# A graph layer on one core: two of eighty gathers fetched row by row instead of one of forty, with the evacuation and the staging moved to VectorE

## The diff under test

- A body of the loop now has twenty chunks, and there are 20 bodies. In all but the first body, two gathers of eighty (chunks 3 and 12, tile 3) are fetched by rows: 52 rows of each tile by SyncE, in seven parts between its edge loads, and 76 by ScalarE, in pieces of at most 28. That makes 38 such tiles instead of 39.
- The sources of these tiles are multiplied by 256 once, on VectorE, and stored as a table of byte offsets in DRAM. Each row is then addressed by its byte offset, where it was addressed by its node.
- ScalarE does only the row fetches in the loop. The copy out of PSUM and the staging are on VectorE.
- Nodes are finished in parts of 300, four groups of 75 a part, where it was 150 in two groups of 75. The loop therefore has 40 finishes where it had 80.
- The source indices are loaded for ten chunks at a time, where it was five.

```diff
-    ROW_U = 2
+    ROW_U = (3, 12)
-    ROW_HALF = P // 2
+    ROW_SP = 52
+    ROW_LOAD = 28
+    ROW_SPAN = 7
 ...
+            dve.wait_ge(row_src_in, 16)
+            dve.tensor_scalar(row_off[:, :, :], row_src[:, :, ROW_J::J], float(D * 4), None, ALU.mult
+                              ).then_inc(row_off_made, 1)
 ...
-        def fetch_rows(eng, kind, first, past, landed):
-            nodes_read = nc.values_load_multi_w_load_instructions(
-                row_idx[0:1, first:past], engines=[kind], min_val=0, max_val=N - 1,
+        def load_offsets(kind, r, first, past):
+            offsets = nc.values_load_multi_w_load_instructions(
+                row_at[r][0:1, first:past], engines=[kind], min_val=0, max_val=(N - 1) * D * 4,
                 skip_runtime_bounds_check_because="the sources are nodes")[1]
-            for p, node in zip(range(first, past), nodes_read):
-                eng.dma_start(comb[ROW_K][p:p + 1, ROW_J, 0:D], h_table[bass.ds(node, 1), :]).then_inc(landed, 16)
+            return dict(zip(range(first, past), offsets))
+
+        def fetch_rows(eng, offsets, r, first, past, landed):
+            slot = (U + ROW_U[r]) % RING
+            for p in range(first, past):
+                eng.dma_start(comb[slot][p:p + 1, ROW_J, 0:D].bitcast(mybir.dt.uint8),
+                              h_bytes[bass.ds(offsets[p], D * 4)].rearrange("(a b) -> a b", a=1)).then_inc(landed, 16)
 ...
+            def gather_body(i, with_rows):
+                for t in range(SB):
+                    k = t // 2
+                    if t % 2 == 0:
+                        pool.wait_ge(idx_in[k], 16 * i + 16)
+                    for u in range(t * U, (t + 1) * U):
+                        pool.wait_ge(turned, SC * i + (FIRST + u - (RING - 1)))
+                        gather((U + u) % RING, h_table, src_idx[k][:, u % (2 * U), :],
+                               ROW_J if with_rows and u in ROW_U else J)
 ...
-            def body(i, with_rows):
-                for u in range(RING):
-                    chunk(RING * i + (FIRST + u), FIRST + u)
-                    if with_rows and u in ROW_AT:
-                        ...
-                    if u % U == 2:
-                        ...
-                        stage((2 * i + u // U) * FIN, HALF)
+            def fetch_tile(i, r):
+                act.wait_ge(turned, SC * i + (FIRST + ROW_U[r] - RING + 1))
+                act.sem_inc(act_rows_begun, 1)
+                act.wait_ge(row_at_in[r], 16 * i)
+                act.sem_inc(act_rows_begun, 1)
+                for first in range(ROW_SP, P, ROW_LOAD):
+                    past = min(first + ROW_LOAD, P)
+                    offsets = load_offsets(mybir.EngineType.Activation, r, first, past)
+                    fetch_rows(act, offsets, r, first, past, rows_by_act[r])
+            with act.Fori(1, BODIES) as i:
+                for r in range(ROW_TILES):
+                    fetch_tile(i, r)
 ...
+            def evacuate(n, k):
+                dve.wait_ge(turned, n + 1)
+                dve.wait_ge(multiplied, n - 1)
+                dve.tensor_copy(comb_t[k % 2][:, :, :], ps_t[k % 2][:, :].rearrange("p (j e) -> p j e", j=J)
+                                ).then_inc(evacuated, 1)
+            def stage(f, n):
+                own = acc[:, :, bass.ds(f * FIN, FIN)].rearrange("q c (s p) -> q c s p", s=FS)
+                dve.wait_ge(added, n)
+                dve.wait_ge(deg_added, n)
+                dve.tensor_copy(groups_of_sums(sums, FP, FS), own).then_inc(staged, 1)
 ...
-            def body(i, first=False):
-                for u in range(RING):
-                    n, k = RING * i + (FIRST + u), FIRST + u
+            def body(i):
+                for u in range(SC):
+                    n, k = SC * i + (FIRST + u), FIRST + u
                     one_hot(n, k)
+                    evacuate(n, k)
+                    if u % (2 * U) == U + 2:
+                        stage(2 * i + u // (2 * U), n - 2)
                     message(n - 1, k - 1)
                     add_window(n - 2, k - 2)
-                    if u % U == 4:
-                        finish(2 * i + u // U, u // U, 1 if first else i + 1)
+                    if u % (2 * U) == U + 4:
+                        finish(2 * i + u // (2 * U), u // (2 * U), i + 1)
```

More of the change, by code:

```diff
@@ L33, in gnn_kernel, with row_parts @@
     FIRST = LAG * U
-    BODIES = (STEPS - LAG) // 2
-    assert LAG + 2 * BODIES == STEPS
+    SB = 4
+    SC = SB * U
+    BODIES = (STEPS - LAG) // SB
+    assert LAG + SB * BODIES == STEPS and SC % RING == 0 and LAG % 2 == 1 and SB % 2 == 0
     MIDDLE = BODIES // 2
     PAIRS = RAW // 2
-    ROW_U = 2
-    ROW_K = U + ROW_U
+    ROW_U = (3, 12)
+    ROW_TILES = len(ROW_U)
     ROW_J = J - 1
-    ROW_HALF = P // 2
[L45 to L49, removed]
+    ROW_SP = 52
+    ROW_LOAD = 28
+    ROW_SPAN = 7
+    ROW_BY_SP, ROW_BY_ACT = 16 * ROW_SP, 16 * (P - ROW_SP)
+    def row_parts(first, past):
+        parts = {}
+        for r, (u, to) in enumerate(((u, u + ROW_SPAN) for u in ROW_U)):
+            cuts = [first + 4 * (q * ((past - first) // 4) // (to - u)) for q in range(to - u + 1)]
+            loaded = first
+            for q in range(to - u):
+                at, end = (u + q) % SC, None
+                if cuts[q] == loaded:
+                    most = min(to - u, q + SC - at)
+                    loaded = end = max(c for c in cuts[q + 1:most + 1] if c - cuts[q] <= ROW_LOAD)
+                parts[at] = (r, cuts[q], cuts[q + 1], end)
+        return parts
+    SP_PARTS = row_parts(0, ROW_SP)
+    assert len(SP_PARTS) == ROW_SPAN * ROW_TILES and all((U + u) % RING not in (U - 1, RING - 1) for u in ROW_U)
     NK = N // P
@@ L57, in gnn_kernel @@
     assert 0 < REST <= P
-    FIN = 150
-    HALF = FIN // 2
+    STEP_FIN = 150
+    FIN = 2 * STEP_FIN
+    FS, FP = 4, 75
     NP = 125
-    LOOP_FIN = STEPS - LAG
+    LOOP_FIN = (STEPS - LAG) // 2
     EXTRA = (N - LOOP_FIN * FIN) // (2 * NP)
     G_FIN = N // (2 * NP)
-    assert LOOP_FIN * FIN + EXTRA * 2 * NP == N and G_FIN * 2 * NP == N and LOOP_FIN == 2 * BODIES
+    assert LOOP_FIN * FIN + EXTRA * 2 * NP == N and G_FIN * 2 * NP == N and LOOP_FIN == SB // 2 * BODIES and FS * FP == FIN
     C = D + 1
@@ L138, in gnn_kernel @@
         comb = [sb(f"comb{k}", [P, J, F]) for k in range(RING)]
-        src_idx = [sb(f"src_idx{k}", [P, U, J], i32) for k in range(2)]
-        row_idx = sb("row_idx", [1, P], i32)
+        first_idx = sb("first_idx", [P, LAG, U, J], i32)
+        src_idx = [sb(f"src_idx{k}", [P, 2 * U, J], i32) for k in range(2)]
+        row_src = sb("row_src", [BODIES, ROW_TILES, CHUNK], i32)
+        row_off = sb("row_off", [BODIES, ROW_TILES, P], i32)
+        row_at = [sb(f"row_at{r}", [1, P], i32) for r in range(ROW_TILES)]
         onehot = [sb(f"onehot{k}", [P, J, WIN]) for k in range(U)]
@@ L157, in gnn_kernel @@
         g_onehot = comb[1][0:GE, :, :].rearrange("p j f -> p (j f)")[:, 0:GN]
[L159 to L162, removed]
+        sums = sb("sums", [P, 2, FIN])
+        more_sums = [sums, sb("more_sums", [P, 2, FIN])]
+        x_part, h_part, res = ([sb(f"{name}{k}", [NP, FS * D]) for k in range(2)] for name in ("x_part", "h_part", "res"))
+        xh, upd = sb("xh", [NP, FS * D]), sb("upd", [NP, FS * D])
         assert EXTRA == 2
@@ L179, in gnn_kernel @@
         x_in = [sem(f"x_in{g}") for g in range(len(PIECES))]
+        first_idx_in = [sem(f"first_idx_in{s}") for s in range(LAG)]
         idx_in = [sem(f"idx_in{k}") for k in range(2)]
@@ L196, in gnn_kernel @@
         h_in = [sem(f"h_in{k}") for k in range(RING)]
-        row_idx_in, row_loads_begun = sem("row_idx_in"), sem("row_loads_begun")
-        act_rows_begun = sem("act_rows_begun")
-        rows_by_sp, rows_by_act = ([sem(f"rows_by_{name}{h}") for h in range(2)] for name in ("sp", "act"))
+        row_src_in, row_off_made, row_table_stored = sem("row_src_in"), sem("row_off_made"), sem("row_table_stored")
+        row_at_in = [sem(f"row_at_in{r}") for r in range(ROW_TILES)]
+        rows_by_sp, rows_by_act = ([sem(f"rows_by_{name}{r}") for r in range(ROW_TILES)] for name in ("sp", "act"))
+        sp_rows_begun, act_rows_begun = sem("sp_rows_begun"), sem("act_rows_begun")
         idx_loads_begun, gathers_begun = sem("idx_loads_begun"), sem("gathers_begun")
@@ L220, in gnn_kernel, with nodes_of, groups, groups_of_sums @@
         FLAG_MAX = 2 * P + 2 * TAIL + CHUNKS + 1
[L222 to L223 removed]
+        def nodes_of(tensor, first, p, s=2):
+            return tensor[bass.ds(first, s * p), :].rearrange("(s p) f -> p s f", s=s)
+        def groups(tile, p, s):
+            return tile[0:p, 0:s * D].rearrange("p (s f) -> p s f", s=s)
+        def groups_of_sums(tile, p, s):
+            return tile[:, :, 0:s * p].rearrange("q c (s p) -> q c s p", s=s)
         def after_loop(e):
             return LOOP_FIN * FIN + e * 2 * NP
[L228 to L230 removed]
+        def load_offsets(kind, r, first, past):
```

(192 more changed lines are left out.)

59 lines of the change are left out of this document (32 added, 27 removed).

## What the kernel has to compute

```python
h = maximum(layernorm(x), 0)
msg = relu(concatenate([h[src], edge], axis=1) @ W_pre + b_pre)   # 212500 x 128
z_sum = segment_sum(msg, dst)
deg = segment_sum(ones, dst)
z = z_sum / maximum(deg, 1)
g = relu(z @ W_up + b_up) + h
return x + where(deg > 0, g, h)
```

## Where the time went without the edit

| what | value |
|---|---|
| measured time | 2068.89 us (2067.76 to 2069.75) |
| the profiled execution: its own time, its span | 2070.14 us, 2068.3 us |
| busy: TensorE, VectorE, ScalarE, GpSimd | 1302.7, 961.3, 319.7, 1550.9 us |
| indirect gathers on GpSimd | 1581 from `h_table`, 40 from `x` |
| single-row DMAs | 2496 on SyncE's queue, 2496 on ScalarE's |
| chain that ended last | SPq 67%, issue 21%, GpSimd 5% |
| last gather of the loop begins | 2047.66 us |

### Profiler output for the unedited kernel

The page is one execution under the profiler, slowest core; times in us unless marked ns, Lnnn a source line. Parts: engine busy times, 40 slices in busy tenths (PEclk is TensorE's granted clock), DMA queues, the critical chain, the costliest instruction groups (busy, mean ns, idle before and its releaser), DMA issues.

```text
span 2068.3 us, 48986 instructions
## 1 busy us (share of the span) xinstructions
PE 1302.7 (63%) x8994; PEld 1233.5 (60%) x8994; DVE 961.3 (46%) x2750; ACT 319.7 (15%) x587; POOL 1550.9 (75%) x1630
## 2 busy tenths in 40 slices
PE   1855656666666666666656565666666666666666
PEld 0855556666565666656656555665656566656566
DVE  7834444444444444444445444444444444444444
ACT  6511111111111111111111111111111111111111
POOL 7777777777777777777777777777777777777774
PEclk9977787787878777787777877778787877787877
DMA  6323223332323232222323222223232322223221
GB/s 177 87 52 58 59 57 59 60 62 57 60 57 59 57 59 60 57 59 57 60 57 60 57 59 58 59 60 62 57 59 57 59 58 59 59 57 60 57 59 30
DMA packets 384518, 127.15 MB, mean 61 GB/s; under 512 B 357185, under 2 KB 357451, under 8 KB 384411
## 3 DMA queue, kind: packets, MB, share of 16 engines
q1 hardware_dynamic: 327598, 73.02, 16.7%
q0 software_dynamic: 51904, 53.23, 13.3%
q10 hardware_dynamic: 4992, 0.65, 0.2%
HBM read 120.32 MB, written 6.40 MB: 61 GB/s over the span
## 4 chain that ended last, share of the span: by engine, by line
SPq 67%; issue 21%; POOL 5%; DVE 2%; PE 2%; ACT 1%; DMA 1%; ACTq 1%; POOLq 0%; DVEq 0%
SPq L233 34%; SPq L229 13%; SPq L244 11%; POOL comb L409 5%; SPq L240 2%; SPq L310 2%; SPq L301 2%; SPq L302 1%; SPq L324 1%; ACT nodes L474 1%; DVE stats L707 1%; PE bank L589 1%; SPq L293 1%; ACTq L233 0%; PE bank L599 0%
## 5 line engine op out<-in xcount | busy, mean ns | idle before, releaser
L409 POOL DMA_INDIRECT comb<-h_table,src_idx x1581 | 1509.1, 955 | 483.9 <-issue 475.0
L589 PE MATMUL bank<-w_pre,comb_t 128*128 128x128 f32 x3320 | 571.5, 327 | 282.7 <-ACT comb_t L497 280.2
L819 DVE TENSOR_TENSOR msg<-bank,b_neg 128x512 f32<-128x512 f32 x415 | 286.3, 690 | 979.7 <-PE bank L589 958.9
L589 PEld LDWEIGHTS bank<-w_pre,comb_t 128*128 128x128 f32 x3320 | 512.0, 235 | 332.2 <-ACT comb_t L497 304.7
L599 PE MATMUL bank<-onehot,msg 128*128 128x64 f32 x3320 | 515.9, 310 | 0.6 <-DVE msg L819 0.6
L599 PEld LDWEIGHTS bank<-onehot,msg 128*128 128x128 f32 x3320 | 510.1, 234 | 1.4 <-DVE msg L819 1.3
L583 PE MATMUL bank<-ident,comb 128*128 128x128 f32 x1660 | 313.8, 323 | 305.3 <-DMA comb<-h_table 289.3
L497 ACT ACTIVATE comb_t<-bank 128x512 f32<-128x512 f32 x415 | 242.0, 593 | 1295.7 <-PE bank L583 790.5
L583 PEld LDWEIGHTS bank<-ident,comb 128*128 128x128 f32 x1660 | 242.4, 183 | 311.5 <-issue 302.2
L829 DVE TENSOR_REDUCE deg_win<-onehot 128x64 f32<-128x256 f32 x415 | 244.9, 590 | 49.9 <-issue 10.7
L812 DVE TENSOR_TENSOR onehot<-iota,rel_cols 128x256 f32<-128x256 f32 x415 | 176.4, 425 | 9.0 <-issue 8.8
(11 more groups left out here) (96 smaller groups left out, 151.5 us busy)
## 6 DMA issues: line engine op xcount, KB each, us to landing
comb<-in_edge_attr_dram SPq DMA_DIRECT2D x415, 128.0 KB
comb<-h_table ACTq DMA_DIRECT2D x2496, 0.2 KB
comb<-h_table SPq DMA_DIRECT2D x2496, 0.2 KB
comb<-h_table,src_idx POOLq DMA_INDIRECT x1581
x_part<-in_x_dram SPq DMA_DIRECT2D x80, 37.5 KB
h_part<-h_table SPq DMA_DIRECT2D x80, 37.5 KB
out_dram<-res SPq DMA_DIRECT2D x80, 37.5 KB
nodes<-in_x_dram SPq DMA_DIRECT2D x3, 768.0 KB, 10.0
```

The costliest lines, as they stand in the source:

```text
L409: pool.indirect_dma_start(out=comb[k][:, j, 0:D], out_offset=None, in_=table[:, :], in_offset=bass.IndirectOffsetOnAxis(ap=index[:, j:j + ...
L589: last = pe.matmul(ps_m[k % 2][:, j * F:(j + 1) * F], comb_t[k % 2][:, j, :], w_pre[:, :], start=True, stop=True)
L819: dve.tensor_tensor(msg[k % 2][:, :, :], ps_m[k % 2][:, :].rearrange("p (j f) -> p j f", j=J), b_neg[:, :].unsqueeze(1).broadcast_to([P, J ...
```

## Forecast, written ahead of the run

The prediction took GpSimd's gather stream to bound the loop. It summed 2068.9 us before, 1.3 for one more gather and 1.5 for gathers lengthened by staging to 2071.7, and predicted 2071.5 us, range 2065 to 2085.

## Measured

About level: a run takes 0.28% more time than it did.

The changed kernel took 2074.19 us, the median of seven executions (2071.86 to 2077.05), against 2068.91 us (2067.55 to 2069.75) for the kernel before: a ratio of 1.0028, with a 95% interval of 1.0016 to 1.0040. It is slower by 5.3 us. The profiled execution took 2071.86 us, the shortest of the seven, with a span of 2070.1 us; that of before, at 2070.14 us, was the longest of its set. The two traces therefore show less than the whole difference.

The account below looks back on a forecast made before the run.

Parts of the forecast that it names:

- GpSimd sets the time: In the loop, GpSimd's gather stream, about 1.26 us a gather, has no hole; relieving SyncE gains nothing at the end.
- One more gather, 1.26 us: GpSimd loses 38 tiles to row fetches instead of 39, so it issues 1622 gathers instead of 1621: +1.26 us.
- The hold of gathers by VectorE: Staging copies within SBUF on VectorE lengthen gathers by 0.2 us; half of 40 gives at most 4 us, counted 1 to 2.
- The rival, each staging holding GpSimd for its whole length: 40 stagings on VectorE, up to 0.9 us each: 36 us, time 2106 us, half 2088; only slower overall has a chance, 0.32.
- The copy out of PSUM is no hold: The evacuation on VectorE reads PSUM and leaves gathers undisturbed: next to four such copies a gather took 0.95 us.

## Afterwards

### Why the prediction was right, and which term was too small

The forecast was 2071.5 us, with a range of 2065 to 2085 us; the kernel took 2074.19 us, 5.3 us more than before where the sum gave 2.8 us. The forecast thought a time within 0.2% of before the likeliest (0.55) and one slower by more than that less likely (0.32); it is slower by 0.28%. The bound and the one gather more were right; the term for gathers that VectorE holds was too small.

**GpSimd sets the time: right.** The forecast was that GpSimd's stream of gathers has no hole and that a freer SyncE buys nothing at the end. In the changed kernel SyncE waits 615 us where it waited 25 us, and the time did not fall. Where the changed kernel's gathers were freed of holds by VectorE, its time followed, from 2074.2 us to 2054.3 us, and two executions of the unedited change differ by 2.9 us in span and 3.0 us in the length of their gathers.

**One more gather, 1.26 us: right.** 38 tiles are fetched by rows instead of 39, so GpSimd issues 1622 gathers in place of 1621 (without the tail's), each a step of 1.25 to 1.26 us.

**The hold of gathers by VectorE: the right mechanism, the term too small.** A held gather is one that takes longer than the usual 0.94 us because of an operation on VectorE. The forecast took 1.5 us for such holds, all of it for the 40 copies that stage the sums, and put the rest of VectorE's work at nothing. The copies held 11 and 14 gathers in the two traces of the change, by 1.5 and 1.6 us in all, so that price came out. What was left out are the finishes' additions, which have two inputs in SBUF, and of which the last runs straight into the next one-hot comparison, so that one gather was held for 0.57 us. A held gather can be counted to the operation that ran 0.12 us behind its start (its usual 0.94 us less the 0.82 us that it takes once released). Counted so, the finishes' additions held 14 gathers by 1.3 us in the kernel before, and 23 by 3.6 us and 33 by 5.0 us in the changed kernel. There are half as many of them as before (80, not 160) and each takes 0.42 us instead of 0.29 us; why so much larger a share of them meets a gather is not shown. The comparison and the degrees have 14.3 us before, 12.8 and 14.1 us after.

**The main cause of the slowdown is that the finishes' additions and the staging, on VectorE, hold more of GpSimd's gathers.** With these two freed of holds in the changed kernel and nothing else changed, it took 2067.65 us instead of 2074.19 us (2075.84 us when the unedited kernel was run again), 6.5 to 8.2 us less. That is more than the measured 5.3 us, as the edit also frees what the finishes held in the kernel before. The same edit was not made in the kernel before. With the comparison and the degrees freed in both kernels, finishes and staging held gathers by 0.6 us in the kernel before and by 5.6 us in the changed kernel. These 5.0 us stand beside the 4.0 us of the slowdown that the one gather more leaves. How they divide between the additions and the staging is known by this counting alone.

The forecast had such a hold among its own rows: the gather of 1.14 us from which it took the price of a staging ends 0.82 us behind this operation of the kernel before, which is no copy but an operation with two inputs in SBUF, as the finishes' additions are:

```profile
27.21 0.58 DVE L782 TENSOR_TENSOR base_ok<-base_row,base_min 1x415 int32<-1x415 int32 x1
```

**The rival, each staging holding GpSimd for its whole length (up to 36 us): refuted.** Of the 40 stagings 11 and 14 held a gather, by 1.5 and 1.6 us in all. A staging of 600 elements took 0.48 us and not 0.9 us, and it holds a gather only for what is left of it.

**The copy out of PSUM is no hold: right.** With the finishes, the staging, the comparison and the degrees freed, the changed kernel still makes its 400 copies out of PSUM on VectorE, and its gathers take 0.944 us on average; two of some 1560 took over 0.97 us, and neither stood behind such a copy. With the copy and the staging alone moved to VectorE, in the kernel before, the time rose by 2.5 us; in its trace 1.4 us of that show in catching up behind SyncE's late rows, which the changed kernel does not wait for at its end; the rest stays open.

**What the forecast missed about SyncE.** In the loop its queue had no hole either, and this made it a second bound 2 us behind the first: that long TensorE's last turn of a whole chunk waited for a gather in the kernel before. Freed of the comparison's and the degrees' holds, the kernel before fell only from 2067.9 to 2065.5 us, since TensorE then waited for rows from SyncE; the changed kernel with the same edit fell to 2059.4 us. The change is thus worth 6 us, but only together with an edit that it does not contain, and by itself it shows as a loss.

The Trainium skill, "SBUF — State Buffer", section "Who interferes with whom", states that a VectorE instruction with two inputs in SBUF contends with a GpSimd instruction that reads SBUF. The forecast had drawn on that section for copies alone. The traces agree: a gather, which reads its indices from SBUF, ends 0.82 us behind the operation that held it, and with one operand of the comparison and of the degrees in PSUM the held time of the changed kernel fell from 19.2 to 7.0 us.

### What to carry to other kernels

Where GpSimd's gathers set the time, VectorE's choice of operands is part of the critical path even when VectorE is far from busy: look in the timeline for gathers above the usual length and for what ended just before they did, and put one operand of such an operation in PSUM. When two engines are both without holes, relieving either can show little (here 2.4 us for one and a loss for the other), and an edit that frees the first must be timed with the relief of the second. When a kernel's executions spread more than before, compare two profiles of it: here the 2.9 us between two executions were the 3.0 us between their held gathers.

### What the runs showed of the hardware

- An indirect gather on GpSimd that takes 0.94 us alone was held by VectorE operations with two inputs in SBUF until 0.82 us before its own end; two such operations in a row held a gather by up to 0.57 us.
- In all gathers so held in the two kernels, one of these operations was running 0.12 us behind the gather's start. One that ran only later, 0.82 us behind the start, left the gather at its 0.94 us (101 comparisons and 21 additions of finishes in the changed kernel). A copy within SBUF held a gather there too: five stagings that began 0.44 to 0.52 us into a gather put its end 0.12 us behind their own.
- Giving VectorE's additions and comparisons an operand in PSUM, and letting the staging add a zero from there instead of copying, took 20 us (2074.2 to 2054.3 us) off a kernel in which VectorE was 59% busy.
- The loads of instructions rose from 0.13 to 1.59 MB, and no time was found for them: span less held time is 2051.3 us before and 2050.9 us after. From the pages before and after:

```profile
q14 instruction: 16, 0.13, 0.0%
...
q14 instruction: 194, 1.59, 0.2%
```
- A copy of 600 elements a partition within SBUF took VectorE 0.48 us, while one of 512 elements out of PSUM took 0.69 us. From the costliest groups after, all shapes apart:

```profile
L918 DVE COPY sums<-acc 128x600 f32 x38 | 18.2, 479 | 0.0
```
